# Layer 1's normalization of every graph but the last: from ScalarE to GpSimd, with per-row columns

**Profile.** One profiled execution on the slowest core, in us unless ns is written; L12 is line 12 of the kernel. 1 busy time (PEld: TensorE's weight loads), 2 busy tenths in 40 slices (PEclk: granted clock), 3 DMA queues, 4 the chain that ended last, 5 costly groups with the idle time before them and its releaser, 6 DMA issues.

```text
span 376.5 us, 10104 instructions
## 1 busy us (share of the span) xinstructions
PE 360.7 (96%) x2746; PEld 344.9 (92%) x2746; DVE 327.0 (87%) x1075; ACT 332.7 (88%) x834; POOL 310.6 (83%) x391
## 2 busy tenths in 40 slices
PE   7999998999999999999999999999999999999971
PEld 6898897999999999999999999999999999999961
DVE  2798887998988999898889988988998998889884
ACT  2579969999999999999999999999999999999972
POOL 0228799889988988899888889988898899989973
PEclk9999999999999999999999999999999999999998
DMA  7749526254455434444543444355444445532212
GB/s 185 220 120 164 124 64 163 82 139 116 112 139 139 112 105 118 125 107 130 139 126 109 106 125 125 106 139 139 109 120 106 125 103 134 140 85 57 56 33 82
DMA packets 98256, 44.51 MB, mean 118 GB/s; under 512 B 71360, under 2 KB 98240, under 8 KB 98240
## 3 DMA queue, kind: packets, MB, share of 16 engines
q1 hardware_dynamic: 97136, 43.28, 44.9%
q10 hardware_dynamic: 1104, 1.05, 0.9%
HBM read 27.53 MB, written 8.39 MB: 95 GB/s over the span
## 4 chain that ended last, share of the span: by engine, by line
PE 85%; POOL 4%; ACT 3%; DMA 2%; DVE 2%; issue 2%; POOLq 0%; ACTq 0%; DVEq 0%
PE bank L305 22%; PE bank L301 22%; PE bank L302 22%; PE bank L347 14%; PE bank L391 4%; DMA wq_s<-in_L_gnn_Wq_dram 1%; DMA wo_s<-in_L_gnn_Wo_dram 1%; ACT prob L545 1%; POOL rstd L1009 1%; POOL x_bo L1046 1%; POOL h_lo L1039 1%; ACT y L507 1%; DVE w_lo L698 1%; PE bank L326 0%; DVE z_a L739 0%
## 5 line engine op out<-in xcount | busy, mean ns | idle before, releaser
L507 ACT ACTIVATE y<-y,affine 128x256 f32<-128x256 f32 x124 | 67.8, 596 | 9.0 <-POOL affine L1015 7.4
L518 ACT ACTIVATE square<-y,ln_sum 128x256 f32<-128x256 f32 x124 | 61.7, 500 | 11.0 <-DVE y L767 10.9
L301 PE MATMUL bank<-w_lo,nb_hi 128*128 128x256 f32 x256 | 68.9, 291 | 1.4 <-ACT nb_hi L567 1.4
L302 PE MATMUL bank<-w_hi,nb_hi 128*128 128x256 f32 x256 | 66.2, 281 | 0.0
L1046 POOL TENSOR_TENSOR x_bo<-x_s,bo_r 128x512 f32<-128x512 f32 x32 | 41.5, 1296 | 21.1 <-DMA bo_r<-in_L_gnn_bo_dram 10.6
L305 PE MATMUL bank<-w_hi,nb_lo 128*128 128x256 f32 x256 | 51.7, 283 | 0.9 <-DVE nb_lo L698 0.9
L698 DVE TENSOR_TENSOR nb_lo<-bank,nb_hi 128x512 fp32r<-128x512 f32 x64 | 43.8, 688 | 8.4 <-ACT nb_hi L567 8.3
L301 PEld LDWEIGHTS bank<-w_lo,nb_hi 128*128 128x128 f32 x256 | 48.3, 189 | 2.2 <-ACT nb_hi L567 2.2
L1009 POOL TENSOR_TENSOR rstd<-var_eps,minus_half 128x2 f32<-128x2 f32 x64 | 44.9, 701 | 5.0
L302 PEld LDWEIGHTS bank<-w_hi,nb_hi 128*128 128x128 f32 x256 | 48.3, 189 | 0.0
L720 DVE TENSOR_SCALAR_CACHE_REDUCE mask_n<-adj_s 128x256 bf16<-128x256 int32 x128 | 48.1, 413 | 0.1
(11 more groups left out here) (129 smaller groups left out, 1240.0 us busy)
## 6 DMA issues: line engine op xcount, KB each, us to landing
x_blocks<-in_x_dram SPq DMA_DIRECT2D x128, 64.0 KB, 2.4
adj_s<-in_adj_dram SPq DMA_DIRECT2D x32, 256.0 KB, 2.8
x_s<-in_x_dram SPq DMA_DIRECT2D x32, 256.0 KB, 2.9
out_dram<-y SPq DMA_DIRECT2D x31, 256.0 KB, 2.2
mask_t<-mask_n SPq DMA_TRANSPOSE x64, 2.4
w_s<-in_L_gnn_W_dram SPq DMA_DIRECT2D x1, 512.0 KB, 5.5
wk_s<-in_L_gnn_Wk_dram ACTq DMA_DIRECT2D x1, 256.0 KB, 3.8
wq_s<-in_L_gnn_Wq_dram SPq DMA_DIRECT2D x1, 256.0 KB, 5.2
```

What stands on the lines that cost most here:

```text
L301: pe.matmul(dst, a_hi, b_lo, start=(n == 0), stop=False)
L302: pe.matmul(dst, a_hi, b_hi, start=False, stop=False)
L507: act.activation(y, y, ACT.Identity, bias=affine[:, g % 2, layer, 0, t:t + 1], scale=affine[:, g % 2, layer, 1, t:t + 1]).then_inc(norm_se ...
L518: act.activation(square[:, T * layer + t, :], (o_ps, z_ps)[layer][t][:, 0:D] if g == G - 1 else y[:, t, :], ACT.Square, scale=-float(D), b ...
```

**Timings so far.**

| what | value |
|---|---|
| time, median of 3 | 378.32 us (377.98 to 378.83) |
| the profiled execution's own time | 378.29 us |
| its span | 376.5 us |
| busy PE | 360.7 us (96%) |
| busy DVE | 327.0 us (87%) |
| busy ACT | 332.7 us (88%) |
| busy POOL | 310.6 us (83%) |
| granted TensorE clock, mean | 0.997 |

**Reference program.**

```python
# layer 0: masked attention
Q, K, V = x @ Wq, x @ Wk, x @ Wv
sc = where(adj == 0, -inf, (Q @ K.T) / 16);  w = softmax(sc)
h = layer_norm(x + (w @ V) @ Wo + bo, gamma0, beta0)
# layer 1: two masks (adj == 1, adj == 2), each divided by its row's degree
for j in (0, 1):
    mask = (adj == j + 1);  nb[j] = (mask / (mask.sum(-1) + 1e-13)) @ h
y = relu(concat(nb) @ W + b) + h
out = layer_norm(y, gamma1, beta1)
# layer_norm: (y - mean) * rsqrt(var + 1e-5) * gamma + beta
```

**Modification.** The two ACT activations per graph that apply `affine` to `y1` become two `tensor_scalar` instructions on POOL, (y * scale + bias), each 128x256 in float32 with its scale and its bias as a column of one value per row. They stand on POOL between the x bias of the step and the product with gamma. ACT's squares of layer 1 get a wait for its own squares of the graph before.

```diff
-            def norm(layer, p, g, t):
-                y = (y0, y1)[layer][:, g % 2, t, :]
-                wait(act, affine_set[layer], p + g + 1)
-                act.activation(y, y, ACT.Identity, bias=affine[:, g % 2, layer, 0, t:t + 1],
-                               scale=affine[:, g % 2, layer, 1, t:t + 1]).then_inc(norm_set[layer], 1)
+            def norm(p, g, t):
+                y = y0[:, g % 2, t, :]
+                wait(act, affine_set[0], p + g + 1)
+                act.activation(y, y, ACT.Identity, bias=affine[:, g % 2, 0, 0, t:t + 1],
+                               scale=affine[:, g % 2, 0, 1, t:t + 1]).then_inc(norm_set[0], 1)
             def squares(layer, p, g):
...
                 wait(act, var_set[layer], p + g - 1)
+                if layer == 1:
+                    wait(act, squares_set[1], T * (p + g))
...
             def step(p, c):     # ACT
...
-                if there(c - 3) and c - 3 < G - 1:
-                    for t in range(T):
-                        norm(1, p, c - 3, t)
...
+            def normed(p, g):   # POOL
+                for t in range(T):
+                    y = y1[:, g % 2, t, :]
+                    pool.wait_ge(const_set, 4)
+                    wait(pool, affine_set[1], p + g + 1)
+                    pool.tensor_scalar(y, y, affine[:, g % 2, 1, 1, t:t + 1], affine[:, g % 2, 1, 0, t:t + 1],
+                                       ALU.mult, ALU.add).then_inc(norm_set[1], 1)
...
             def step(p, c):     # POOL
...
                 if there(c + 1):
                     x_bias(p, c + 1)
                 if there(c - 3) and c - 3 < G - 1:
+                    normed(p, c - 3)
                     scaled(p, c - 3)
```

More of the change, by code:

```diff
@@ L592, in step @@
                         for t in range(T):
-                            norm(0, p, c - 1, t)
+                            norm(p, c - 1, t)
                     else:
@@ L646, in _ @@
             for t in range(T):
-                norm(0, 0, 0, t)
+                norm(0, 0, t)
             act.wait_ge(v_made, 2)
@@ L662, in _ @@
             for t in range(T):
-                norm(0, 0, 1, t)
+                norm(0, 1, t)
             for d in range(C):
@@ L675, in _ @@
             for t in range(T):
-                norm(0, 0, 2, t)
+                norm(0, 2, t)
             for d in range(C):
@@ L683, in _ @@
             h_high(0, 2)
-            for t in range(T):
-                norm(1, 0, 0, t)
             steps(act, step)
@@ L1087, in _ @@
             root_gamma(1, gamma1_r)
+            normed(0, 0)
             scaled(0, 0)
```

**Forecast.** PE bound the kernel before; afterwards POOL would, at 10.25 + 1.88 = 12.13 us a step, 1.28 us over PE's. About 28 steps add 36 us, less about 1 us of lead: 413 us predicted, range 396 to 426 us.

**After the run.** New time over old: 1.084, so slower.

The changed kernel takes 410.37 us (median of 4 runs, 409.85 to 412.45), against 378.22 us before: a ratio of 1.084, with a 95% interval of 1.081 to 1.087. It is slower by 32 us. The range given was 396 to 426 us.

The account below looks back on a forecast made before the run.

Parts of the forecast that it names:

- PE sets the pace: Middle of the kernel before the change: PE busy for all 180 us at full clock, 10.85 us a step.
- POOL's lateness reaches PE in every step: PE's next neighbour product needs h_lo from in-order POOL: 1.28 us a step, about 28 steps, 36 us less about 1 us.
- The price of the instructions: Two new POOL instructions a graph: 858 ns each from the nearest row, plus 0.08 us each, 1.88 us in all.
- The 0.6 us of POOL's waits for ACT counted as room: POOL's waits ahead of variance (0.43 us) and h_lo (0.23 us) taken as free, leaving about 10.25 us of own work.
- The way to no loss: At most 0.3 us per new instruction fits POOL's 0.6 us; PE keeps pace, 378 us; chance 0.06 for within 0.2%.
- ACT's relief and its new wait: Two activations leave ACT, which limits nothing, and its added wait is for something long done: no gain from the relief.
- The clock full throughout: PE's granted clock was expected to stay full after the change; no size given.

**Why the prediction was right, and which of its steps were not.**

The prediction had the direction and, by luck in the sum, nearly the size. The kernel is slower by 32 us because two instructions on POOL lengthen a cycle that was already all but as long as the step. POOL makes layer 0's affine columns, ACT applies them and works in order up to layer 1's squares, and POOL works in order from layer 1's statistics back to the next affine columns. That cycle took 10.81 us before, in a step without slack, where the mean step was 10.86 us and PE's; with 1.2 us more it takes 11.99 us, and the mean step is 11.98 us. PE is dragged along: it waits for ACT's exponentials, which stand in the middle of ACT's part of the cycle. With the normalization left out of both engines the kernel took 378.9 us, so the whole loss belongs to the POOL instructions. About half of it is the cycle's and half POOL's own work: with POOL's x bias (a part of its work for the next graph) moved ahead of layer 1's statistics, the changed kernel took 394.5 us. In that order POOL waits for ACT no more in the steady part, and its own 11.37 us a step are the limit. So of the 1.12 us that a steady step lost, 0.51 us are POOL's own work over PE's step and 0.61 us the cycle's.

- "PE sets the pace" before the change: right, as far as known. The kernel before took the same 378.4 us with the x bias moved ahead of layer 1's statistics, which takes 1.25 us out of the cycle, and the changed one with layer 1's normalization left out of both engines took 378.9 us, with ACT relieved; no run made PE's own work shorter. The full busy share of PE was weak evidence for it, though. In the changed kernel with the x bias moved PE still shows 179.98 of 180 us busy, at a step of 11.37 us. The Trainium skill, in Perfetto Trace Analysis, section Identifying the Most-Contended Engine, says that matmul busy time does not show how close PE is to its limit, and names the weight loads' busy time as better; this case's traces agree, with 167.80 us of weight loads in that stretch where the kernel before had 173.97.
- POOL's lateness reaches PE in every step, as PE waits for POOL's h_lo, with about 1 us of lead to use up first: the first half is right, the path failed. The loss is 1.13 us in each of 28 steps, 31.5 us, and PE's part of the chain of waits fell from 85% to 7%. But PE did not wait for h_lo. In the changed kernel h_lo was finished at 196.66 us and first used at 197.91, 1.25 us later; in the kernel before it was 183.22 and 184.47, the same 1.25 us. It was 1.2 to 1.3 us throughout the steady part of both kernels. That lead was never used up, and so nothing comes off the loss for it. PE's wait was for ACT's exponentials, 15 times and 8.5 us between 120 and 300 us.
- The price of the instructions, 0.86 us each with 0.08 us between, 1.88 us a graph: this term was mis-sized. Each took 0.56 us, and the pair 1.20 us from start to start, or 0.68 us less. The 858 ns came from a tensor_scalar of the same shape with one operation and no second one. In the run with other forms, two operations with constants took 0.41 us and one operation with a column 0.94 us: what is dear is the form with a single operation. The Trainium skill, in GPSIMD Engine Reference, section Elementwise — side-by-side cycle accounting, gives 769 ns for 512 elements as the best case; half of that, some 385 ns for 256 elements, is an estimate from that page, and the form with two constants is near it, the single-operation form far above.
- The 0.6 us of POOL's waits for ACT counted as room, so that the new work would first fill them: this step failed. The waits are part of the cycle. With one tile alone on POOL, 0.65 us a graph, the kernel took 395.7 us with a step of 11.45 us, where room of 0.6 us would have given about 380 us.
- That the time came out only 3 us under the 413 us predicted is luck. A price 0.68 us too high and room 0.6 us too large cancel almost wholly: 10.25 + 1.88 is 12.13, 10.81 + 1.20 is 12.01, and the step measured 11.98. With the right price alone the prediction's way would have given 10.25 + 1.20 = 11.45 us a step and some 394 us, below its own range. That is what the changed kernel took once the x bias was moved and POOL's own work was the limit.
- The way to no loss, 0.3 us each, does not follow from the prediction's own sum: with 0.08 us of distance each the pair takes 0.76 us, 0.16 us more than the room, and the sum gives about 382 us.
- ACT's relief and its new wait, both worth nothing: right, by the 378.9 us without normalization.
- The clock full throughout: right in the steady part, where it is 1.00, and wrong for a moment. PE waited 2.26 us for ACT's exponentials up to 60.42 us, and the granted clock was 0.67 from 60 to 62 us, 0.50 (the lower level, 1.2 GHz) from 62 to 64 and 0.97 from 64 to 66. In the kernel before the same wait was 1.04 us and the clock stayed at 1.00. POOL's step there was 1.2 us longer than before the change, hardly more than the other steps.

**What to carry to other kernels.**

A wait on an engine that is not the bottleneck is room only if what it waits for does not itself wait, in order, for that engine: follow both in-order engines once round, add up the cycle, and compare it with the step before adding anything to it. The distance once round is always one step; what counts is whether each hand-over ends a wait. Where a cycle is the limit, moving an instruction that belongs to no link of it into the wait shortens the step; here one such move gave 16 us in the changed kernel and nothing in the kernel that PE bound. A wait that stands in the program is not yet a wait in time: PE's program waits for h_lo, but the trace shows that it was there 1.2 to 1.3 us early in every step of the steady part, and that PE was held by another product. A price for an instruction is taken from a row with the same number of operations and the same kinds of operands, or it is a guess, even if shape and type agree.

**What the runs showed that was not expected.**

A GpSimd tensor_scalar on a 128x256 float32 tile took 0.41 us with two operations and constants and 0.56 us with two operations and columns, but 0.86 us with one operation and a constant and 0.94 us with one operation and a column. Leaving out the addition made it about 0.4 us longer. The one operation was a multiplication in both cases; other operations and the reason were not tried.

The step followed the cycle closely, with what was added to it measured from start to start (the last row is a single run):

| added behind layer 1's statistics, us | 10.81 + added | step measured | time, us |
|---|---|---|---|
| 0.65 (one tile) | 11.46 | 11.45 | 395.7 |
| 1.20 (both tiles) | 12.01 | 11.98 | 410.4 |
| 1.41 (both tiles, other forms) | 12.22 | 12.21 | 417.1 |
